# A masked and a biased attention with two quantised feed-forwards: the second norm's variance derived, the mask in row tiles, weight preparation in the last batch, turned maxima on VectorE

**Profile.** One profiled execution on the slowest core, in us unless ns is written; L12 is line 12 of the kernel. 1 busy time (PEld: TensorE's weight loads), 2 busy tenths in 40 slices (PEclk: granted clock), 3 DMA queues, 4 the chain that ended last, 5 costly groups with the idle time before them and its releaser, 6 DMA issues. The chain is left out here.

```text
span 3569.4 us, 61752 instructions
## 1 busy us (share of the span) xinstructions
PE 3217.0 (90%) x17066; PEld 1801.4 (50%) x17066; DVE 2678.0 (75%) x5970; ACT 2008.8 (56%) x3049; POOL 1038.5 (29%) x1212
## 2 busy tenths in 40 slices
PE   3899999999998799999778999999999986999999
PEld 1444554545543577777433444444444433777776
DVE  4567666666653699999458888888888864999997
ACT  2355554545544233333249999999999983333333
POOL 3445555555541122222211111112111100222222
PEclk9699999999997899999869999999999977999999
DMA  3445555555551111111253444344434410111111
GB/s 99 124 136 156 150 149 150 144 149 148 157 142 43 36 44 50 44 47 44 87 176 102 116 134 125 107 123 135 113 110 131 118 46 30 44 47 47 47 44 42
DMA packets 257679, 351.17 MB, mean 98 GB/s; under 512 B 25808, under 2 KB 148560, under 8 KB 257616
## 3 DMA queue, kind: packets, MB, share of 16 engines
q1 hardware_dynamic: 257616, 350.40, 34.4%
HBM read 180.43 MB, written 150.99 MB: 93 GB/s over the span
## 5 line engine op out<-in xcount | busy, mean ns | idle before, releaser
L689 DVE CUSTOM_DVE_ANT_0 b_s_ps<-b_s_ps,b_table 128x512 f32<-128x512 f32 x1024 | 690.0, 715 | 215.1 <-PE b_s_ps L961 194.0
L683 DVE TENSOR_REDUCE a_top<-a_s_ps 128x2 f32<-128x256 f32 (+3 forms) x512 | 421.7, 824 | 272.0 <-PE a_s_ps L970 271.3
L835 ACT ACTIVATE a_probs<-a_st_ps 128x1024 f32<-128x1024 f32 (+3 forms) x512 | 357.4, 700 | 369.2 <-PE a_st_ps L991 368.6
L824 ACT ACTIVATE b_st_ps<-b_table 128x1024 f32<-128x1024 f32 x512 | 523.8, 1023 | 10.5
L835 ACT ACTIVATE b_probs<-b_st_ps 128x1024 f32<-128x1024 f32 x512 | 516.4, 1009 | 18.5 <-PE b_st_ps L991 18.0
L1420 PE MATMUL f_down<-wd_t,f_h_t 128*128 128x256 f32 x1536 | 360.6, 385 | 34.6 <-DVE f_x_out L1295 32.9
L1191 POOL TENSOR_TENSOR f_h_dq<-f_h_q,f_h_scale 128x704 f32<-128x704 f32 x128 | 177.7, 1388 | 677.5 <-DVE f_h_q L1269 677.5
L1351 ACT ACTIVATE f_h_bowl<-f_h_norm 128x704 bf16<-128x704 f32 x128 | 101.2, 790 | 466.6 <-DVE f_h_norm L1282 466.6
L1397 PE MATMUL f_gate<-wgu_t,f_z_t 128*128 128x352 f32 x1024 | 348.3, 463 | 5.3 <-ACT f_z_t L1340 3.0
L1401 PE MATMUL f_up<-wgu_t,f_z_t 128*128 128x352 f32 x1024 | 347.1, 462 | 0.0
L1420 PEld LDWEIGHTS f_down<-wd_t,f_h_t 128*128 128x128 f32 x1536 | 287.2, 190 | 97.1 <-DVE f_x_out L1295 48.8
(11 more groups left out here) (172 smaller groups left out, 5321.9 us busy)
## 6 DMA issues: line engine op xcount, KB each, us to landing
qk_rows<-a_parts SPq DMA_DIRECT2D x192, 256.0 KB
qk_rows<-b_parts SPq DMA_DIRECT2D x192, 256.0 KB
a_q_stack<-qk_rows SPq DMA_DIRECT2D x128, 192.0 KB, 3.3
a_k_stack<-qk_rows SPq DMA_DIRECT2D x128, 192.0 KB, 4.3
b_q_stack<-qk_rows SPq DMA_DIRECT2D x128, 192.0 KB, 3.7
b_k_stack<-qk_rows SPq DMA_DIRECT2D x128, 192.0 KB, 4.3
a_swapped<-a_plain SPq DMA_DIRECT2D x128, 128.0 KB, 3.1
a_x_in<-in_x SPq DMA_DIRECT2D x16, 512.0 KB, 5.4
```

Of the source, the lines that this page charges most:

```text
L683: dve.tensor_reduce(out=top[:, g, :].rearrange("p (f c) -> p f c", f=2)[:, :, col], in_=s_ps[:, :, 0:keys_of(qt)], op=ALU.max, axis=AX.X)\
L689: ins = dve.tensor_tensor_reduce(out=s_ps[:, f, :], in0=s_ps[:, f, :], in1=table[:, HT * t + 2 * hp + f, P * qt:P * qt + L], scale=1.0, sc ...
L824: act.activation(st_ps[s % 2][:, :, :], table[:, head:head + 2, P * kt:P * kt + L], ACT.Copy)\
L835: act.activation(probs[:, ko % 2, 2 * pr:2 * pr + 2, first:L], st_ps[s % 2][:, :, first:L], ACT.Exp, scale=SCALE if rotary else 1.0).then_ ...
```

**Starting point.**

| | us |
|---|---|
| median of 3 runs (3544.93 to 3570.47) | 3560.8 |
| the profiled execution, its own time | 3571.11 |
| its span in the profile | 3569.4 |
| PE busy (share of the span) | 3217.0 (90%) |
| DVE busy | 2678.0 (75%) |
| ACT busy | 2008.8 (56%) |
| POOL busy | 1038.5 (29%) |
| mean of one: mask matmul (L970) | 0.229 |
| mean of one: second norm's bn_stats (L641), bn_aggr (L646) | 0.414, 0.158 |
| mean of one: turned maxima, ScalarE's copy (L812) and high part (L815) | 0.267, 0.309 |
| mean of one: turned maxima, VectorE's low part (L697) | 0.452 |

**Reference program.**

```python
# x: (16, 512, 256); 16 heads of 16; all float32
x = x + attn_a(layernorm(x))     # normalises its input once more, with gamma and beta; rotary; causal
x = x + ffn(layernorm(x))        # fp4_linear three times, same weights in both
x = x + attn_b(layernorm(x))     # no rotary, no mask, a bias by the distance of query and key
x = x + ffn(layernorm(x))

def attn_a(x):                   # x is already a layernorm's output
    mu, var = mean(x), mean(square(x - mu))
    xn = (x - mu) * rsqrt(var + 1e-5) * ln_gamma + ln_beta
    q, k, v = heads(xn @ Wq + bq), heads(xn @ Wk + bk), heads(xn @ Wv + bv)
    q, k = apply_rope(q), apply_rope(k)
    scores = einsum('bhid,bhjd->bhij', q, k) / sqrt(16)
    scores = scores * mask + (1.0 - mask) * -1000000000.0      # mask: lower triangle
    out = einsum('bhij,bhjd->bhid', softmax(scores), v)
    return x + out.reshape(B, L, D) @ Wo + bo

def fp4_linear(x, w):            # both quantised in blocks of 16 to the fp4 grid, and back
    return einsum('bsk,nk->bsn', fp4_quant_dequant(x), fp4_quant_dequant(w))

def ffn(x):
    return fp4_linear(silu(fp4_linear(x, w_gate)) * fp4_linear(x, w_up), w_down)
```

**Modification.** The second norm's mean is taken as zero and its variance worked out on GpSimd from the first's (var * rstd * rstd), so its `bn_stats` and `bn_aggr` go and its application, `norm_again`, has one operand less. The causal mask is added by four fp32r matmuls over 64 rows each, in place of two bf16 matmuls over 128 rows. The weights' quantisation is spread over the ticks of the last batch, their turns and copies over two ticks of the body behind it. VectorE takes the turned maxima from PSUM, negates them and makes both parts, as the first thing in its step, in both attentions; ScalarE has no part in it any more. In attention b the four matmuls that open its PSUM banks take other operands and stand ahead of the wait for the constants.

```diff
 TICKS = 32
-FAR = -1e30
-PREP_TICK = 6
+FAR = -2.0 ** 100
+DIVIDE_TICKS = ((4, 5, 6, 7, 8), (16, 17, 18, 19, 20))
+MAGNIFY_TICKS = (10, 22)
+ROUND_TICKS = ((11, 12, 13, 14), (23, 25, 27, 29))
+TURN_TICKS = (2, 4)
 CONST_TICK = 18
 SROWS = 3 * DH
 NI = 4
...
 KT_ORDER = (0, 3, 1, 2)
 QT_ORDER = (0, 1, 3, 2)
 PV_LAG = 3
-STATS_TICK = {True: (3, 10), False: (4,)}
-APPLY_TICK = {True: (9, 16), False: (15,)}
+STATS_TICK = {True: 3, False: 4}
+APPLY_TICK = {True: (9, 10, 13, 14), False: (15, 16, 17, 18)}
+AGAIN_TICK = (15, 16, 16, 18)
 COS_LAG, ROPE_LAG, ADD_LAG = 2, 4, 5
 HIGH_LAG = 6
 LOW_LAG = {True: 7, False: 2}
-SCALE_TICK = {True: (7, 15), False: (9,)}
+SCALE_TICK = {True: 7, False: 9}
 FIRST_TICK, LATE_TICK = 19, 3
 RES_TICK = {True: (21, 23, 25, 27), False: (19, 20, 21, 22)}
...
-    def divide(self, dve, i):
+    def divide(self, dve, i, k):
 
         wv, nv, m = self.views(i)
-        dve.wait_ge(self.loaded[i], (16, 64)[i])
-        dve.wait_ge(self.padded, 1)
-        self.chain(dve, dve.tensor_reduce(out=self.amax[:, 0:m], in_=wv, op=ALU.max, axis=AX.X,
-                                          apply_absolute_value=True))
-        self.chain(dve, dve.tensor_scalar(self.scale[:, 0:m], self.amax[:, 0:m], 1.0 / 6.0, 1e-12, ALU.mult, ALU.max))
...
+        if k == 0:
+            dve.wait_ge(self.loaded[i], (16, 64)[i])
+            dve.wait_ge(self.padded, 1)
+            self.chain(dve, dve.tensor_reduce(out=self.amax[:, 0:m], in_=wv, op=ALU.max, axis=AX.X,
+                                              apply_absolute_value=True))
+        if k == 1:
+            self.chain(dve, dve.tensor_scalar(self.scale[:, 0:m], self.amax[:, 0:m], 1.0 / 6.0, 1e-12,
+                                              ALU.mult, ALU.max))
...
+        if k == 4:
+            dve.tensor_tensor(nv, wv, self.inverse[:, 0:m].unsqueeze(2).to_broadcast([P, m, BLK]), ALU.mult)\
+                .then_inc(self.normed, 1)
...
-        ident16, mask_qk = (sb(n, [P, P], BF16) if rotary else None for n in ("ident16", "mask_qk"))
+        pick_half, mask_half = (sb(n, [P, 2, P], F32R) if rotary else None for n in ("pick_half", "mask_half"))
...
             if rotary:
-                pool.memset(mask_qk[:, :], 0.0).then_inc(set_up, 1)
-                pool.wait_ge(set_up, 6)
-                pool.affine_select(out=mask_qk[:, :], in_=mask_qk[:, :], compare_op=ALU.is_ge, fill=FAR,
-                                   base=0, pattern=[[-1, P]], channel_multiplier=1).then_inc(set_up, 1)
+                picks, masks = (r[:, 0:2 * P].rearrange("p (a n) -> p a n", a=2) for r in (rope_c, rope_s))
+                pool.memset(rope_c[:, 0:2 * P], 0.0).then_inc(set_up, 1)
+                pool.memset(rope_s[:, 0:2 * P], 0.0).then_inc(set_up, 1)
+                pool.wait_ge(set_up, 7)
+                for f in range(2):
+                    for a in range(2):
+                        own = picks[64 * f:64 * (f + 1), a, :]
+                        pool.affine_select(out=own, in_=own, compare_op=ALU.not_equal, fill=1.0, base=64 * a,
+                                           pattern=[[-1, P]], channel_multiplier=1).then_inc(set_up, 1)
+                        own = masks[64 * f:64 * (f + 1), a, :]
+                        pool.affine_select(out=own, in_=own, compare_op=ALU.is_ge, fill=FAR, base=64 * a,
+                                           pattern=[[-1, P]], channel_multiplier=1).then_inc(set_up, 1)
+                pool.wait_ge(set_up, 15)
+                pool.tensor_copy(pick_half[:, :, :], picks).then_inc(set_up, 1)
+                pool.tensor_copy(mask_half[:, :, :], masks).then_inc(set_up, 1)
+                pool.wait_ge(set_up, 17)
                 pool.wait_ge(weights.ident_set, 2)
-                pool.tensor_copy(ident16[:, :], ident[:, :]).then_inc(set_up, 1)
             else:
...
-            def norm_scale(p, k):
-
-                pool.wait_ge(aggr_done, at(p, norms, k + 1))
-                pool.tensor_tensor(var_eps[:, k, :], mv[:, k, :, 1], eps4[:, :], ALU.add).then_inc(eps_added, 1)
-                pool.wait_ge(eps_added, at(p, norms, k + 1))
-                pool.tensor_tensor(rstd[:, k, :], var_eps[:, k, :], power4[:, :], ALU.pow).then_inc(rstd_done, 1)
+            def norm_scale(p):
+
+                pool.wait_ge(aggr_done, p + 1)
+                pool.tensor_tensor(var_eps[:, 0, :], mv[:, :, 1], eps4[:, :], ALU.add).then_inc(eps_added, 1)
+                pool.wait_ge(eps_added, at(p, norms, 1))
+                pool.tensor_tensor(rstd[:, 0, :], var_eps[:, 0, :], power4[:, :], ALU.pow).then_inc(rstd_done, 1)
+                if rotary:
+                    pool.wait_ge(rstd_done, at(p, norms, 1))
+                    pool.tensor_tensor(var_half[:, :], mv[:, :, 1], rstd[:, 0, :], ALU.mult).then_inc(var_halved, 1)
+                    pool.wait_ge(var_halved, at(p, 2, 1))
+                    pool.tensor_tensor(var_half[:, :], var_half[:, :], rstd[:, 0, :], ALU.mult).then_inc(var_halved, 1)
+                    pool.wait_ge(var_halved, at(p, 2, 2))
+                    pool.tensor_tensor(var_eps[:, 1, :], var_half[:, :], eps4[:, :], ALU.add).then_inc(eps_added, 1)
+                    pool.wait_ge(eps_added, at(p, norms, 2))
+                    pool.tensor_tensor(rstd[:, 1, :], var_eps[:, 1, :], power4[:, :], ALU.pow).then_inc(rstd_done, 1)
...
-            def statistics(p, k, t):
-
-                if k == 0 and t == 0:
+            def statistics(p, t):
+
+                if t == 0:
                     dve.wait_ge(x_loaded, at(p, 16, 16))
-                if k:
-                    dve.wait_ge(normed, at(p, norms * NT, t + 1))
-                source = y if k else x_in
-                dve.bn_stats(stats[:, k, t, :], source[:, t, :]).then_inc(stats_done, 1)
+                dve.bn_stats(stats[:, t, :], x_in[:, t, :]).then_inc(stats_done, 1)
                 if t == NT - 1:
-                    dve.wait_ge(stats_done, at(p, norms * NT, (k + 1) * NT))
+                    dve.wait_ge(stats_done, at(p, NT, NT))
                     dve.sem_inc(gate, 1)
                     for a in range(NT):
-                        ins = dve.bn_aggr(mv[:, k, a, :], stats[:, k, a, :])
+                        ins = dve.bn_aggr(mv[:, a, :], stats[:, a, :])
                     ins.then_inc(aggr_done, 1)
 
-            def norm_apply(p, k, t):
-
-                source, out = (y if k else x_in), (z if k == norms - 1 else y)
+            def norm_apply(p, t):
+
                 if t == 0:
-                    dve.wait_ge(rstd_done, at(p, norms, k + 1))
+                    dve.wait_ge(rstd_done, at(p, norms, 1))
                     since(dve, res_made, at(p, NT, 0))
+                    if not rotary:
+                        since(dve, zt_done, at(p, DT, 0))
+                dve.tensor_scalar((y if rotary else z)[:, t, :], x_in[:, t, :], mv[:, t, 0:1], rstd[:, 0, t:t + 1],
+                                  ALU.subtract, ALU.mult).then_inc(normed, 1)
+
+            def norm_again(p, t):
+
+                if t == 0:
+                    dve.wait_ge(rstd_done, at(p, norms, 2))
                     since(dve, zt_done, at(p, DT, 0))
-                dve.tensor_scalar(out[:, t, :], source[:, t, :], mv[:, k, t, 0:1], rstd[:, k, t:t + 1],
-                                  ALU.subtract, ALU.mult).then_inc(normed, 1)
+                dve.wait_ge(normed, at(p, norms * NT, t + 1))
+                dve.tensor_scalar(z[:, t, :], y[:, t, :], rstd[:, 1, t:t + 1], None, ALU.mult).then_inc(normed, 1)
...
-            def max_low(p, t, g):
-                dve.wait_ge(m_high, at(p, 4, 2 * t + g + 1))
+            def max_parts(p, t, g):
+
+                n = at(p, 4, 2 * t + g + 1)
+                dve.wait_ge(m_turned, n)
+                dve.tensor_scalar(m_turn[:, :], misc[0:2 * HT, 0:P], -1.0, None, ALU.mult).then_inc(m_copied, 1)
+                since(dve, m_loaded[t if g else 1 - t][1 - g], at(p, 64, 64 if t or g else 0))
+                dve.wait_ge(m_copied, n)
+                dve.tensor_copy(m_parts[:, 0, :], m_turn[:, :]).then_inc(m_high, 1)
+                dve.wait_ge(m_high, n)
                 dve.tensor_tensor(m_parts[:, 1, :], m_turn[:, :], m_parts[:, 0, :].bitcast(FP32), ALU.subtract)\
                     .then_inc(m_low, 1)
...
-                    if weights and only(b, -1) and s == PREP_TICK:
-                        for i in range(2):
-                            weights.divide(dve, i)
-                            weights.round(dve, i)
                     for tick, kind, args, off in JOBS:
                         if tick == s - 1 and ok(b + off):
+                            if kind == "turn_max":
+                                max_parts(b + off, *args)
                             if kind == "turn_o":
                                 normalise(b + off, *args)
                             if kind == "out":
...
                         copy_o(*last[0:3])
                     if ok(score_unit(b, s)[0]):
```

(111 more changed lines are left out.)

**Outcome.** The kernel now needs 3.0% more time.

| | before | after |
|---|---|---|
| median of 4 runs, us | 3564.5 (3544.9 to 3570.5) | 3692.6 (3648.5 to 3718.7) |
| after over before, 95% interval | | 1.030 (1.026 to 1.034) |
| the profiled execution, us | 3571.1 | 3718.7 |

The ratio is that of the two runs of after with the highest granted clock of TensorE (3648.5 and 3679.8 us); the profiled execution is one of the two others, so its distance to before, 148 us, is more than the usual one.

What follows compares the result with a forecast made beforehand. It took TensorE as busiest in the first attention (807 of 860 us), ScalarE in the second (955 of 1000). Sum: 3560.8 - 36 + 4 + 22 + 25 - 22 - 22, about 3532 us; 3488 to 3582 us, 8 times in 10.

Steps and rivals of the forecast that it cites:

- The step of the prediction that failed: Both attentions: turned maxima cost VectorE two more short operations, mostly while it would wait for scores; no time was added.
- Attention b: predicted -22 us: Second attention: ScalarE loses 37 us of work; VectorE's score loop gets work ahead of its maximum, so 22 us gained.
- +25 for the mask: First attention: two matmul pairs instead of one, 0.10 us more per 512 units, 51 us if exposed, about half taken.
- -22 for the statistics: First attention: the second norm's statistics go, 37 us of VectorE over 16 batches, of which 22 us gained.
- The start: Before the loop: weight work that TensorE waits for goes, 36 us gained, less about 4 us of added GpSimd set-up.
- the give-back: Last batch and tail: the moved weight work is only partly hidden and the turns stand in the tail, 22 us lost.
- The strongest way to a slower time: Mask pairs fully exposed (+51) and maxima using up both attentions' gains: about 3600 us; slower by over 1% given 0.16.

**Why the prediction was wrong.**

A gain of 29 us was predicted (3532 us); the kernel became 3.0% slower.

**The main cause: VectorE's operations on the turned maxima (a copy out of PSUM, a high and a low part) stand ahead of its score maximum.** The scores have one PSUM buffer, which TensorE can't fill again until the maximum has been taken from it. The step of the prediction that failed: it gave these operations no price, because VectorE would "mostly" be waiting for scores when they run. They run when the scores are there already. Moving the two parts behind the maximum, on the same engine, with the copy left in front, took the kernel from 1.030 of before to 1.001 (3551.1 us); with copy and high part back on ScalarE it was 0.999 (3543.3 us). With the old mask, the maxima alone cost 89 us (3620.5 against 3531.5 us). It is their place, not the work, that costs: VectorE does the same operations in the kernel that takes 3551.1 us.

**They were not short either, as the prediction called them.** In attention b the high part took 0.25 us and the low part 0.28 us; in attention a 0.47 and 0.89 us on the mean, and in one place (from 403.23 us), with GpSimd's operations of 1.30 and 1.27 us beside them, 0.91 and 1.25 us. The copy out of PSUM took 0.28 us in a and 0.27 us in b. The Trainium skill (SBUF — State Buffer, section "SBUF: two separate sides") says that VectorE and GpSimd share one pair of ports as an exclusive lock, held for a whole instruction, and that VectorE takes it for operations in a 2-port performance mode and, against a GpSimd operation that reads SBUF, for those with two SBUF inputs. The rows agree: the two operations that read SBUF are stretched where GpSimd is busy, and the one that reads PSUM is not. In the place named, the high part ends 0.08 us and the low part 0.13 us behind the GpSimd operation beside it. Over attention a (165 to 1165 us) the low part took 0.28 us in the 10 cases with no GpSimd operation beside its start, 0.59 us beside GpSimd's copy of 0.6 us (4 cases), 0.72 us beside its operations of 0.73 us (13) and 1.27 us beside one of 1.27 us that reads the rotary tables (24).

**Attention b: predicted -22 us, measured +44 us.** The prediction saw ScalarE busy 955 of 1000 us and let 22 of the 37 us that are taken from it reach the end. This step failed. ScalarE was freed of 64 x 0.58 = 37 us, and nothing came of it: b takes 1137.6 us with the maxima on ScalarE and 1136.8 us with them on VectorE and the parts behind the maximum. The loop that sets b's pace is score, maximum, next score: about 1.4 us of VectorE and 0.7 us of TensorE, 2.15 us for the unit shown here, and 32 such units make 68.8 of the 70.0 us that a batch takes. TensorE does its other work in between and is itself busy 940 of 1000 us. In the profile of before this shows in the timeline, where VectorE's maximum starts as soon as the score is there and the next score as soon as the maximum has ended (but for 0.17 us of something else):

```profile
2409.31 0.69 DVE L733 COPY b_o_sb<-b_o_ps 128x512 f32<-128x512 f32 x1
...
2409.50 0.49 PE L961 MATMUL b_s_ps<-b_k_stack,b_q_stack 48*128 48x512 f32 x2
...
2410.19 0.70 DVE L689 CUSTOM_DVE_ANT_0 b_s_ps<-b_s_ps,b_table 128x512 f32<-128x512 f32 x1 [0.20 <-PE b_s_ps L961]
...
2411.65 0.49 PE L961 MATMUL b_s_ps<-b_k_stack,b_q_stack 48*128 48x512 f32 x2 [0.17 <-ACT b_probs L835]
```

Score to next score takes 2.15 us. The same place of the changed kernel:

```profile
2411.11 0.27 DVE L728 TENSOR_SCALAR b_m_turn<-b_misc 16x128 f32<-16x128 f32 x1
...
2411.31 0.50 PE L989 MATMUL b_s_ps<-b_k_stack,b_q_stack 48*128 48x512 f32 x2
2411.62 0.22 DVE L731 CAST b_m_parts<-b_m_turn 16x128 fp32r<-16x128 f32 x1 [0.23 <-DVE b_m_turn L728]
...
2411.87 0.28 DVE L733 TENSOR_TENSOR b_m_parts<-b_m_turn,b_m_parts 16x128 fp32r<-16x128 f32 x1
2412.08 0.67 DVE L769 COPY b_o_sb<-b_o_ps 128x512 f32<-128x512 f32 x1
...
2412.68 0.68 DVE L718 CUSTOM_DVE_ANT_0 b_s_ps<-b_s_ps,b_table 128x512 f32<-128x512 f32 x1
...
2414.12 0.49 PE L989 MATMUL b_s_ps<-b_k_stack,b_q_stack 48*128 48x512 f32 x2 [0.82 <-DVE b_top L718]
```

The scores are ready at 2411.81, their maximum starts at 2412.68, and score to next score takes 2.81 us. The parts fall into the step that also copies the attention's output, which had just fitted beside the score matmul. That is 0.66 us more, and with 64 such steps in b an estimate of 42 us, where 44 were measured. A batch takes 72.6 us instead of 70.0, and TensorE's waits for this maximum grow by 38 us (36.0 to 74.0 us).

**Attention a: predicted +25 for the mask and -22 for the statistics, measured +139 us in the profiled execution.** Two things are in it.

1. The waits for the maximum. With the old mask and the clock held (0.96 in 230 to 970 us) a took 1072.0 us, against 1031.3 us with the maxima put back as well: 41 us.
2. The clock. With the changed kernel's fp32r mask on top of these waits, it stood at 0.82 in that window, and in the profiled execution (3718.7 us) a took 1174.7 us, some 103 us more than with the old mask. By the ratios to before (1.030 and 1.021) the changed kernel's mask adds some 33 us to the old one's time. Four tiles in bf16 gave 0.96, and the kernel took 1.016 of before; one 128-row pair in fp32r gave 0.86 and 1.069. With the waits for the maximum down to 0.6 us or less the fp32r mask ran at 0.97 and 0.98. So in these runs it takes both, the waits for the maximum and fp32r mask matmuls, to keep the clock low. This was in no term of the prediction.

   The clock falls behind such waits with bf16 masks as well: between 230 and 970 us it fell 15 times with the old mask and 15 times with the new one. What differs is how long it stays down, 55 us in all against 259 us. In the changed kernel's trace the clock was at 1.00 up to a wait of 2.05 us for the maximum, then at 0.50 for some 24 us, in which TensorE was busy throughout. The Trainium skill (TensorE: Matmul & The Clock Gate, section "Part 1: The HAM clock gate (the "warmup" mystery)") says that the clock has two levels and is set by how busy TensorE has been of late. The two levels and the fall behind the wait agree with it. Why the operands' type matters stays open. The length of a single wait does not settle it: with the fp32r mask and the maxima on ScalarE, a wait of 3.1 us for another buffer was followed by less than 4 us at half clock.

**The mask's own price: predicted +25 us, measured at most about half of it.** With the maxima on ScalarE the kernel took 3543.3 us with the new mask and 3531.5 us with the old one. The forecast took 0.10 us more a unit; at full clock the trace shows 0.26 us from mask to next group instead of 0.22 us. That is 12 us between medians of runs that overlap, and in one profiled execution of each, a differs by 2.6 us (1033.9 and 1031.3 us). The term was twice too large or more, and its sign is barely shown.

**The statistics: predicted -22 us, no gain that the runs show.** Without them, and with mask and maxima as before, a took 1031.3 us against 1035.4, in one profiled execution of each, and its batches 3 to 14 took 64.2 us each against 63.7. The forecast let half of VectorE's freed 37 us reach the end, though VectorE was busy only 578 of 860 us there; that waits of TensorE for VectorE's evictions would shrink with it was argued and not read from a wait.

**The start was right, and the give-back too large.** The first score of a comes 37 us earlier (36 - 4 predicted). At the other end, with the maxima on ScalarE, the last batch takes 2.0 us more than before (67.5 against 65.5 us) and the way from there to the feed-forward 4.5 us more (62.6 against 58.1 us): some 6 us, where 22 was predicted.

The strongest way to a slower time was named in the prediction, with the maxima ahead of the maximum in it. But it was let use up only the gains of both attentions, and ended at 3600 us; it should have been a term of the sum. With the terms as the runs on one chip measured them (start, end and statistics together -19 us, 3531.5 against 3550.9 us; the mask +12; the maxima +89) the sum is 3560.8 + 82, about 3643 us. The ratio 1.030 makes it 3667 us, and the median is 3692.6 us: some 24 to 50 us are left, which the new mask costs beside the waits over and above its own 12 us. There the granted clock is what differs: the changed kernel's four runs took 3648.5, 3679.8, 3705.3 and 3718.7 us at mean clocks of 0.941, 0.927, 0.920 and 0.916, those with the old mask and the maxima in the same place 3618.1 to 3626.6 us at 0.942 to 0.947.

**What to carry to other kernels.**

Before work is put first in an engine's step, look at what that step does for the loop with a single buffer: in the trace, follow that buffer's writer and reader once round, and if their two times fill the period, an operation ahead of the reader is paid nearly in full (here 0.66 us for 0.77 us of operations), whichever engine has the highest busy share. Work that only has to end within the step belongs behind the reader; a copy that frees another buffer can stand ahead of it where there is time for it. When TensorE gets new waits of a microsecond or two, read the granted clock by stretch beside the time, how often it falls and how long it stays down, and with each change of operand type too.

**What the runs showed of the hardware.**

The type of the mask's operands decided how long TensorE's clock stayed down behind waits of 1 to 2 us. With the maxima in the same place, bf16 masks ran attention a at 0.96, fp32r masks at 0.82 (64-row tiles) and 0.86 (128-row pair). The number of falls does not explain it: 15 with the old bf16 mask and 15 with the fp32r tiles, for 55 and 259 us at half clock in the same 740 us. Why is left open: that fp32r matmuls are slower (328 ns against 227 ns the mean of a 128x128 mask matmul, partly the lower clock itself) goes with it, but no run separates it from other reasons.

VectorE's subtraction of two 16 x 128 SBUF operands, 0.28 us by itself, took as long as the GpSimd operation that ran beside its start: 0.59 us beside one of 0.6 us, 1.27 us beside one of 1.27 us. A copy out of PSUM kept its 0.28 us.
